# Masked attention over a graph: tiles of one row block instead of tiles of a pair of row blocks

### Which function is being tuned?

```python
# x (6144, 128) f32, adj (6144, 6144) int32, input V (6144, 128) f32, weight W (128, 128) f32
h = jnp.maximum(_layernorm(x, axis=-1), 0.0)
anchor_adj = jnp.einsum('md,de,ne->mn', h, weight, input)
scores = jnp.where(adj > 0, anchor_adj, NEG_PAD)
atten = jax.nn.softmax(scores / TEMPERATURE, axis=1)
return x + atten @ input
```

### What does the change do?

A tile is 512 columns of one row block instead of 256 columns of two; its size is the same. All stages that follow the exponential go by row block. In every row block but the last, 7 of 12 tiles go through the crossbar (14 of 24 in two row blocks) and 5 through TensorE; in the last row block 4 and 8. A row block's tiles are split from step 13 on, turned from step 16, multiplied from step 19 and step 27. There are 12 score slots instead of 18 and three adjacency slots instead of two; V is staged in the third until row block 4 needs it. Half of V's low parts are made on VectorE (`v_last`) instead of GpSimd. The transposes of h go to a free accumulator bank.

```diff
-TILE = BANK // 2
+TILE = BANK
-ADJ_RING = 2
-ADJ_UNITS = 6
+ADJ_RING = 3
-DMA_TILES = (2, 2, 2, 2, 2, 3)
-PROB_SLOTS = 18
+PROB_SLOTS = 12
...
-    TURN = STEPS + 4
-    PV_DMA = STEPS + 15
+    EXP = HALF
+    SPLIT = HALF + 1
+    TURN = HALF + 4
     PV_PE = TURN + 3
+    PV_DMA = HALF + 15
...
-    def crosses(u, a):
+    def crosses(r, u, a):
-        return a >= PER_UNIT - DMA_TILES[u % len(DMA_TILES)]
+        if r == RB - 1:
+            return a == 1 and u < UNITS - 2
+        return a == 1 or u == 2
...
+    adj_slot = {r: r % V_ADJ if r < 4 else (r + 1) % ADJ_RING for r in range(RB)}
...
-        planes = sb("planes", [P, PLANE_RING, 2, CH_TILE, 2, P], F16)
+        planes = sb("planes", [P, PLANE_RING, 2, CH_TILE, P], F16)
...
-            def plane_lo(j, u, a):
-                for b in range(2):
-                    pool.wait_ge(plane_hi_done, 2 * d + b + 1)
-                    last = nc.gpsimd.tensor_tensor(planes[:, s, 1, :, b, :], p, planes[:, s, 0, :, b, :],
-                                                   ALU.subtract)
+            def plane_lo(r, u, a):
+                pool.wait_ge(plane_hi_done, d + 1)
+                nc.gpsimd.tensor_tensor(planes[:, s, 1], tile_of(r, u, a), planes[:, s, 0], ALU.subtract
...
                 for c in range(CH_TILE):
-                    for b in range(2):
-                        last = nc.tensor.transpose(ps_pt[:, t % 2, c, b, :], probs[:, slot[j, b, u], col:col + P],
-                                                   ident[:])
+                    last = nc.tensor.transpose(ps_pt[:, t % 2, c, :], tile_of(r, u, a)[:, c, :], ident[:])
...
             def multiply_tile(r, u, a):
+                if p == first_of[j] and j + 1 < PAIRS:
+                    pe.wait_ge(h_scaled, 2 * (j + 2))
...
-                for b in range(2):
-                    nc.scalar.copy(planes[:, s, 0, :, b, :], p).then_inc(plane_hi_done, 1)
+                nc.scalar.copy(planes[:, d % PLANE_RING, 0], tile_of(r, u, a)).then_inc(plane_hi_done, 1)
...
+            def v_last(u):
+                nc.vector.scalar_tensor_tensor(out=v_pair[:, chunks, 1, :],
+                                               in0=chunks_of(v_stage[:, u * UNIT:(u + 1) * UNIT]),
+                                               scalar=v_scale[:, 0:1], in1=v_pair[:, chunks, 0, :],
+                                               op0=ALU.mult, op1=ALU.subtract).then_inc(v_last_done, 1)
```

More of the change, by code:

```diff
@@ L61, in gnn_attention @@
     X_PAIRS = X_BLOCKS // 2
[L63 to L67, removed]
-    TURN = STEPS + 4
-    PV_PE = TURN + 3
-    PV_DMA = STEPS + 15
[L71 to L77, removed]
+    EXP = HALF
+    SPLIT = HALF + 1
+    TURN = HALF + 4
+    PV_PE = TURN + 3
+    PV_DMA = HALF + 15
+    INVERT = 2 * HALF + 1
+    FINISH = PV_DMA + 2 * HALF + 2
+    NORMALISE = 4
+    Q_TURN = 12
+    Q_SCALE = 13
+    END = STEPS * (PAIRS - 1) + FINISH + 2
+    SPLIT_V = {HALF: 0, HALF + 1: 1, HALF + 3: 2, HALF + 7: 3, HALF + 9: 4, HALF + 11: 5}
+    V_BY_POOL = 3
+    VT_SLOT = 0
+    V_ADJ = 2
     U_RING = 4
@@ L83, in gnn_attention @@
     RSTD_STEPS = 6
-    assert D == P and PAIRS >= 4 and N % UNIT == 0 and N // TILE == STEPS
-    assert FINISH - 2 * STEPS < STEPS and Q_TURN < Q_SCALE < STEPS and (Q_TURN - TURN) % PER_UNIT == 2
-    assert (PV_DMA - PV_PE) % PER_UNIT == 0 and RB % X_BLOCKS == 0 and UNITS % ADJ_UNITS == 0
+    assert D == P and PAIRS >= 4 and N % UNIT == 0 and N // TILE == HALF and RB % X_BLOCKS == 0
+    assert FINISH - 2 * STEPS < Q_TURN < Q_SCALE < PV_PE
     def at(G, first, every, count):
-        for j in range(max(0, (G - first) // STEPS - 2), min(PAIRS, (G - first) // STEPS + 1)):
-            k, odd = divmod(G - STEPS * j - first, every)
+        for r in range(max(0, (G - first) // HALF - 2), min(RB, (G - first) // HALF + 1)):
+            k, odd = divmod(G - HALF * r - first, every)
@@ L92, in at, with pair_at @@
             if odd == 0 and 0 <= k < count:
-                yield j, k
-    def crosses(u, a):
-        return a >= PER_UNIT - DMA_TILES[u % len(DMA_TILES)]
-    tiles = [(j, u, a) for j in range(PAIRS) for u in range(UNITS) for a in range(PER_UNIT)]
-    pe_tiles = [k for k in tiles if not crosses(*k[1:])]
-    dma_tiles = [k for k in tiles if crosses(*k[1:])]
+                yield r, k
+    def pair_at(G, first):
+        j, odd = divmod(G - first, STEPS)
+        if odd == 0 and 0 <= j < PAIRS:
+            yield j
@@ L104, in gnn_attention @@
+    def crosses(r, u, a):
+        if r == RB - 1:
+            return a == 1 and u < UNITS - 2
+        return a == 1 or u == 2
+    tiles = [(r, u, a) for r in range(RB) for u in range(UNITS) for a in range(PER_UNIT)]
+    pe_tiles = [k for k in tiles if not crosses(*k)]
+    dma_tiles = [k for k in tiles if crosses(*k)]
     pe_tile = {k: t for t, k in enumerate(pe_tiles)}
     dma_tile = {k: d for d, k in enumerate(dma_tiles)}
-    order = sorted((STEPS * j + (PV_DMA if crosses(u, a) else PV_PE) + PER_UNIT * u + a, j, u, a)
-                   for j, u, a in tiles)
@@ L108, in gnn_attention @@
[L108 to L115, removed]
+    order = sorted((HALF * r + (PV_DMA if crosses(r, u, a) else PV_PE) + PER_UNIT * u + a, r, u, a)
+                   for r, u, a in tiles)
@@ L118, in gnn_attention @@
+    place = {(r, u, a): p for p, (_, r, u, a) in enumerate(order)}
+    first_of = {j: min(p for (r, _, _), p in place.items() if r // 2 == j) for j in range(PAIRS)}
+    last_of = {j: max(p for (r, _, _), p in place.items() if r // 2 == j) for j in range(PAIRS)}
     slot, old, free, busy = {}, {}, [(s, None) for s in range(PROB_SLOTS)], []
-    for G in range(STEPS * PAIRS):
-        j, g = divmod(G, STEPS)
+    for G in range(1, STEPS * PAIRS, 2):
         for due, s, owner in [e for e in busy if e[0] <= G]:
@@ L123, in gnn_attention @@
             free.append((s, owner))
[L124 to L127, removed]
+        r, u = G // HALF, (G % HALF) // 2
+        slot[r, u], old[r, u] = free.pop(0)
+        busy.append((HALF * r + TURN + PER_UNIT * (u + 1), slot[r, u], (r, u)))
+    adj_slot = {r: r % V_ADJ if r < 4 else (r + 1) % ADJ_RING for r in range(RB)}
+    adj_count = {r: sum(1 <= i <= r and adj_slot[i] == adj_slot[r] for i in range(RB)) for r in range(RB)}
+    adj_before = {r: max((i for i in range(r) if adj_slot[i] == adj_slot[r]), default=None) for r in range(RB)}
     with ExitStack() as ctx:
@@ L246, in gnn_attention @@
         vt = probs[:, VT_SLOT:VT_SLOT + UNITS, :].rearrange("p u n -> p (u n)")
-        v_stage = probs[:, V_SLOT:V_SLOT + UNITS, :].rearrange("p u n -> p (u n)")
-        u_stage = planes[:].rearrange("p s h c b k -> p (s h c b k)").bitcast(F32)
+        v_stage = adj_in[:, V_ADJ].rearrange("p u n -> p (u n)").bitcast(F32)
+        u_stage = planes[:].rearrange("p s h c k -> p (s h c k)").bitcast(F32)
         def u_full(h):
@@ L312, in load_v, with load_adj, turn_planes @@
                              ).then_inc(v_loaded[u], 16)
[L314 to L324, removed]
+            def load_adj(r):
+                if adj_before[r] is not None:
+                    sp.wait_ge(masked_done, UNITS * (adj_before[r] + 1))
+                elif adj_slot[r] == V_ADJ:
+                    sp.wait_ge(v_lo_done, V_BY_POOL)
+                    sp.wait_ge(v_last_done, UNITS - V_BY_POOL)
+                sp.dma_start(adj_in[:, adj_slot[r]].rearrange("p u n -> p (u n)"),
+                             blocks_of(adj)[r // X_BLOCKS, r % X_BLOCKS]
+                             ).then_inc(adj_loaded[adj_slot[r]], 16)
+            def turn_planes(r, u, a):
+                d = dma_tile[r, u, a]
                 sp.wait_ge(plane_lo_done, d + 1)
@@ L343, in _ @@
             load_rest_of_first_x()
-            for k in range(UNITS // ADJ_UNITS, ADJ_RING):
-                load_adj(k)
+            load_adj(1)
             for G in range(END):
                 j, g = divmod(G, STEPS)
-                k, odd = divmod(G - 1, 2 * ADJ_UNITS)
-                if odd == 0 and ADJ_RING <= k + ADJ_RING - 1 < 2 * UNITS // ADJ_UNITS * PAIRS:
-                    load_adj(k + ADJ_RING - 1)
+                for r in range(2, RB):
+                    if G == (HALF * (adj_before[r] + 1) + 1 if adj_before[r] is not None else STEPS + 3):
+                        load_adj(r)
                 for a in range(PER_UNIT):
-                    for jj, u in at(G, SEND + a, PER_UNIT, UNITS):
-                        if crosses(u, a):
-                            turn_planes(jj, u, a)
+                    for r, u in at(G, SPLIT, PER_UNIT, UNITS):
+                        if crosses(r, u, a):
+                            turn_planes(r, u, a)
                 t, odd = divmod(j + 2, X_PAIRS)
@@ L357, in _ @@
                     load_x(t)
-                for jj, _ in at(G, FINISH + 1, 1, 1):
+                for jj in pair_at(G, FINISH + 1):
                     store_out(jj)
-            for jj, _ in at(END, FINISH + 1, 1, 1):
-                store_out(jj)
```

(190 more changed lines are left out.)

127 lines of the change are left out of this document (56 added, 71 removed).

### What did one profiled run look like?

One profiled execution on the slowest core, in us unless ns is written; L12 is line 12 of the kernel. 1 busy time (PEld: TensorE's weight loads), 2 busy tenths in 40 slices (PEclk: granted clock), 3 DMA queues, 4 the chain that ended last, 5 costly groups with the idle time before them and its releaser, 6 DMA issues. The chain is left out here.

```text
span 936.5 us, 21519 instructions
## 1 busy us (share of the span) xinstructions
PE 903.0 (96%) x7527; PEld 663.1 (71%) x7527; DVE 822.3 (88%) x1607; ACT 719.4 (77%) x1560; POOL 591.6 (63%) x890
## 2 busy tenths in 40 slices
PE   7769999999999999999999999999999999999987
PEld 4336777777777777677777777776777777777776
DVE  5889899998899988988989989989889998998863
ACT  6877787788777777777777777777777777787785
POOL 4785666656756656666567566566665675666454
PEclk9999999999999999999999999999999999999999
DMA  9669999999999999999999999999999999999966
GB/s 310 253 182 237 284 292 245 265 271 276 271 246 298 272 242 259 295 279 251 261 313 252 255 298 288 249 259 276 289 259 263 288 265 254 285 293 242 261 117 116
DMA packets 348059, 243.70 MB, mean 260 GB/s; under 512 B 330928, under 2 KB 340400, under 8 KB 341936
## 3 DMA queue, kind: packets, MB, share of 16 engines
q1 hardware_dynamic: 347952, 242.33, 102.0%
HBM read 157.35 MB, written 3.15 MB: 171 GB/s over the span
## 5 line engine op out<-in xcount | busy, mean ns | idle before, releaser
L431 POOL TENSOR_TENSOR planes<-probs,planes 128x256 f16<-128x256 f32 x624 | 453.4, 751 | 301.6 <-ACT planes L647 301.6
L832 DVE CUSTOM_DVE_ANT_0 probs<-ps_scores,adj_in,s_unscale 128x1024 f32<-128x1024 f32 x288 | 368.3, 1279 | 13.5 <-PE ps_scores L501 2.7
L655 ACT ACTIVATE probs<-probs,exp_bias 128x1024 f32<-128x1024 f32 x288 | 331.3, 1150 | 11.6 <-DVE exp_bias L847 11.6
L633 ACT CAST pt_hi<-ps_pt 128x512 f16<-128x512 f32 x264 | 153.9, 583 | 141.7 <-PE ps_pt L517 140.1
L647 ACT CAST planes<-probs 128x256 f16<-128x256 f32 x624 | 218.0, 403 | 39.1 <-DMA planes_t<-planes 37.2
L543 PE MATMUL ps_out<-v_pair,planes_t 128*128 128x256 f16 x1248 | 238.2, 273 | 1.1 <-DMA planes_t<-planes 1.1
L813 DVE TENSOR_SCALAR adj_in<-adj_in 128x1024 f32<-128x1024 int32 x288 | 228.6, 794 | 10.9 <-DMA adj_in<-adj 10.9
L499 PE MATMUL ps_scores<-ut_hi,h_hi 128*128 128x512 f16 x576 | 219.0, 380 | 19.5 <-DVE unit_max L832 17.7
L853 DVE TENSOR_TENSOR pt_lo<-ps_pt,pt_hi 128x512 f16<-128x512 f32 x264 | 180.3, 684 | 63.5 <-ACT pt_hi L633 62.7
L545 PE MATMUL ps_out<-v_pair,planes_t 128*128 128x128 f16 x1248 | 222.1, 219 | 0.0
L501 PE MATMUL ps_scores<-ut_hi,h_lo 128*128 128x512 f16 x576 | 218.6, 379 | 0.0
(11 more groups left out here) (70 smaller groups left out, 484.8 us busy)
## 6 DMA issues: line engine op xcount, KB each, us to landing
adj_in<-adj SPq DMA_DIRECT2D x47, 3072.0 KB, 11.3
planes_t<-planes SPq DMA_TRANSPOSE x312, 3.8
probs<-v SPq DMA_DIRECT2D x6, 512.0 KB, 7.4
adj_in<-adj SPq DMA_DIRECT2D x6, 512.0 KB, 8.2
y<-out_sb SPq DMA_DIRECT2D x24, 128.0 KB, 3.0
x_in<-x SPq DMA_DIRECT2D x5, 512.0 KB, 4.3
x_in<-x SPq DMA_DIRECT2D x1, 384.0 KB, 7.7
x_in<-x SPq DMA_DIRECT2D x1, 128.0 KB, 2.2
```

Of the source, the lines that this page charges most:

```text
L431: last = nc.gpsimd.tensor_tensor(planes[:, s, 1, :, b, :], p, planes[:, s, 0, :, b, :], ALU.subtract)
L655: nc.scalar.activation(piece, piece, ACT.Exp, bias=exp_bias[:, b:b + 1], scale=1.0, accum_out=unit_sum[:, j % 2, b, u:u + 1]).then_inc(exp ...
L832: nc.vector.tensor_tensor_reduce(out=probs[:, slot[j, b, u], :], in0=ps_scores[:, n % 2, :], in1=adj_in[:, n // ADJ_UNITS % ADJ_RING, n % ...
```

### How fast was the old version?

| | before |
|---|---|
| time, median of 3 | 935.86 us |
| profiled execution: its own time | 938.41 us |
| profiled execution: span | 936.5 us |
| TensorE busy | 903.0 us (96%) |
| VectorE busy | 822.3 us (88%) |
| ScalarE busy | 719.4 us (77%) |
| GpSimd busy | 591.6 us (63%) |
| granted TensorE clock | 0.997 of full speed |
| DMA traffic | 243.70 MB, 260 GB/s |
| DMA transposes | 312, median 3.8 us from issue to landing |
| adjacency loads of 3,072 KB | 47, median 11.3 us |

### What was predicted before the run?

The prediction took TensorE to bound the kernel wherever the pipeline is full. From 935.9 us it took 10 for fewer transposes, 5 at the start and 3 in the tail, giving 918 us, range 908 to 931.

### Faster or slower?

Slower: a run takes 3.3% more time than it did.

| | before | after |
|---|---|---|
| time, median | 934.96 us (4 runs) | 965.25 us (962.11 to 968.52, 4 runs) |
| ratio | | 1.0333, 95% interval 1.0304 to 1.0363 |
| profiled execution: time, span | 938.41, 936.5 us | 962.17, 960.4 us |
| TensorE busy | 903.0 us (96%) | 906.2 us (94%) |
| VectorE / ScalarE / GpSimd busy | 88 / 77 / 63% | 88 / 73 / 59% |

A forecast was written before the change was run, and what follows sets the result against it.

The forecast's parts named there:

- the other engines don't gain enough work to take over: Full pipeline: GpSimd gets 14 plane tiles instead of 13, ScalarE's two 256-column copies become one, so TensorE stays the bound.
- 84 transposes fewer: TensorE, whole run: turned tiles fall from 264 to 243, which at 0.12 us a transpose saves 10 us.
- the 30.7 us: TensorE, full pipeline: time of a pair's scores and products at 0.107 us per 256-column matmul, leaving 5.3 us for 44 transposes.
- The way to the other side: DMA queue, full pipeline: if truly full at share 1.05, turned planes come late, about 947 us; chance of slower 0.08.
- the 36.0 us: Full pipeline before the change: time of a pair of row blocks, from 50 score matmul steps (25 units) in 75 us.
- Start: First 80 us: products wait for one row block's maximum, reach TensorE about 12 steps earlier; 5 of 11.2 us of gaps go.
- Tail: Last 37 us: work after the last scores halves and the last tiles skip the DMA; 3 of 8.1 us go.

### Why was the prediction wrong?

The forecast was 918 us, in a range of 908 to 931, and faster with a chance of 0.87. Measured were 965.25 us against 934.96.

**The main cause.** The changed kernel is slower because it sends a 14th tile of a pair's 24 through the DMA transpose, and the DMA path (SyncE's issues and the 16 DMA engines behind them) was already full with 13. Four measurements carry this, each beside the old kernel's 935 to 936 us and the changed kernel's 965.25. The changed kernel with 13 tiles through the DMA transpose takes 936.8 us; the old kernel with 14 takes 957.6 us; and with half of the adjacency bytes left out, which go the same way as the tiles, the changed kernel with all its 14 tiles takes 918.6 us and the old one 929.5 us. A pair of row blocks in the full pipeline:

| | 13 tiles | 14 tiles |
|---|---|---|
| old tiling, full loads | 36.98 us | 37.81 us |
| new tiling, full loads | 36.67 us | 38.00 us |
| half loads | 36.45 us (old tiling) | 35.97 us (new tiling) |

With full loads a tile more through the DMA transpose costs 0.8 to 1.3 us a pair; with half loads the 14-tile kernel is 0.5 us a pair faster. The old kernel itself gained 0.5 us a pair from the halved loads, so 13 tiles had cost it something too.

**The step that failed: "the other engines don't gain enough work to take over."** The forecast took TensorE, busy 38.00 of 38.00 us in a stretch in the middle, as the only bound, and from that counted on 10 us from 84 transposes fewer on TensorE. The DMA's extra tile stood in the sum at nothing. The size of the gain agrees with a measurement: four transposes a pair at 0.12 us are 0.48 us, and 36.45 - 35.97 = 0.48 us appear between the two kernels when the adjacency loads are halved. These two kernels differ in the tiling as well, so that the figures are equal to the digit may be luck. (The forecast's working also names 192 products of 256 columns and 192 of 128 a pair. The trace has 96 of each, and the 30.7 us that it gives them together with the scores follow from 96, so the slip moved nothing.) But a full engine doesn't say that nothing else is full. The DMA share was 1.05 in the same stretch, and SyncE's queue issued without a pause. There the change adds work: the full pipeline became 21.6 us longer instead of 10 us shorter.

**The way to the other side was named and given too small a chance.** As the strongest way to a slower kernel, the forecast named a full DMA queue behind which turned planes come late, priced the fourteenth transpose at 1.5 us a pair, and gave 36.8 us a pair and 947 us. The mechanism is the one that happened. The chance of slower, 0.08, was the error. The price was a little high (0.8 to 1.3 us measured), but 36.8 us is only 0.8 us more than the 36.0 us that the forecast took as a pair before, and it doesn't say where the rest of the 1.5 us goes; those 36.0 us were read from a favourable 75 us, where the mean is 36.98. Of the 13 us by which 947 us falls short of what the two traces show (23.9 us longer instead of 11), the start makes 18 and the full pipeline 2, and the tail takes 8 back. What could have been read beforehand: SyncE's issues fill about 680 of 710 us, and a plane lay ready for 4.6 us before its transpose was issued. The time from issue to landing, 3.8 us, doesn't show it (3.7 us after), because it starts only with the issue.

**Start: 5 us gained was forecast, 13.2 us were lost.** The forecast took it that products, which wait for one row block's maximum instead of two, fill TensorE's gaps earlier. They do begin earlier (with the first turned tile at 51.6 us instead of 60.5), but the splitting of tiles does so too, and ScalarE then has the exponentials, the plane copies and V's high parts of the first row block at once: it is busy 19.87 of 20 us from 40 to 60 us, where it was busy 16.24. VectorE makes its low parts in a fixed order among its masks, and stands for 6.17 us until ScalarE has made the high part of the first turned tile:

```profile
50.77 0.69 DVE L847 TENSOR_TENSOR pt_lo<-ps_pt,pt_hi 128x512 f16<-128x512 f32 x1 [6.17 <-ACT pt_hi L631]
51.38 1.27 DVE L826 CUSTOM_DVE_ANT_0 probs<-ps_scores,adj_in,s_unscale 128x1024 f32<-128x1024 f32 x1
```

That second row is the ninth unit's mask-and-add; before it started at 44.74 us, so half of the 13.2 us are lost here. From 60 to 80 us VectorE is the full one (19.73 of 20 us, before 17.02), with masks of up to 1.70 us and the low parts of V that the change gave it (three instructions, 4.7 us in all from 56 to 67 us). TensorE's granted clock is 0.83 from 40 to 60 us, so part of it ran at 1.2 GHz instead of 2.4, after a stretch in which it was busy 16.88 of 20 us; what that cost was not measured apart. No run changes one of these causes alone, so how the 13.2 us divide is read from the trace and not shown. That they come with the tiling and not with the 14th tile is shown: the changed kernel with 13 tiles has the same start, 13.4 us later than before, and the old kernel with 14 is 1.5 us late.

**Tail: 3 us was forecast, 10.9 us came.** From the last masked unit to the end it is 25.6 us instead of 36.5. The forecast's reasons were that half as much is left after the last scores and that the last tiles are not sent through the DMA; both are so in the trace, and how much each gives was not measured apart. The tail is 25.5 to 25.8 us in every kernel with the new tiling and 36.3 to 36.7 us with the old. Start and tail cancel nearly: the new tiling with 13 tiles is even with the old (1.0023, interval 1.0002 to 1.0044).

**What was ruled out.** VectorE's mask operation went from 794 to 937 ns, which looks like a cause: 41 us more work. With GpSimd's instructions cut in half it went back to 866 ns and the time stayed at 967.75 us. With 13 tiles it was 978 ns, and the kernel was 28 us faster. It is not what binds the full pipeline.

**What stays open.** Whether the last limit is time on the 16 DMA engines or the issuing path in front of them is not settled. Moving the adjacency loads to ScalarE's queue did not relieve the transposes, but took 1,008.9 us, so it is not the order in SyncE's queue alone. Fewer than 13 tiles through the DMA transpose were not tried in either tiling.

### What carries over to other kernels?

Two resources can be full at once. Before work is moved off a full engine, look at what it moves onto: for a DMA queue that is the gaps between its issues and how long data lie ready before their issue, not the time from issue to landing. A direct test is to halve some unrelated traffic and leave all else: if the time falls, the path binds. Here, with 13 or 14 transposes of 1.28 us and two loads of 3,072 KB a pair on the same path, a tile's way was worth choosing by the path's balance: 13 tiles were near it and 14 past it.

### What did the runs show of the hardware?

- An issue that stands behind a large transfer is held on the issuing engine. A transpose of 128x1,024 f16 takes 1.23 to 1.29 us to issue; behind a load of 3,072 KB the next ones together take about 8 us more, behind one of 1,536 KB 2.4 to 3.1 us. In the trace this looks like a busy SyncE and not like a wait.
- GpSimd and VectorE hold each other back by the length of an instruction. The mask operation, 690 ns by the median before, takes at most 1,201 ns beside GpSimd's 672 ns instructions and 1,706 ns beside those of 1,161 ns; in the changed kernel with GpSimd's instructions cut in half it is below 1,200 ns again, all but one of 288 times. The Trainium skill, "SBUF — State Buffer", section "SBUF: two separate sides", states that GpSimd and certain VectorE instructions take an exclusive lock of a shared port pair that lasts for the whole instruction; the maxima agree, as they grow by 505 ns where GpSimd's instruction grows by 489. With 512-column instructions VectorE was busy 35.67 of 37 us in the kernel that the DMA no longer held, so it may be the next to bind.
- One 512-column instruction on GpSimd takes 1,161 ns where two of 256 take 1,344, and one copy on ScalarE 617 ns where two take 806. Neither engine was full in the middle of the run, before or after.
